# Four consecutive graph nodes on one SBUF partition, in a four-layer graph network on eight cores

## The chip, the cores and the metric

One Trainium2 chip, eight cores; each core computes one of the eight graphs of the batch, alone and with its own copy of the weights. The time is the device time of the slowest core, in microseconds (us). The kernel before took 206.93 us (median of 3 runs, 206.62 to 211.42).

## The reference, cut to what matters

`x` is [8, 1024, 256] and `adj` [8, 1024, 1024], both f32. Four layers stand in a row, each after a layer norm and a ReLU, and each adds to `x`:

```python
h = relu(layernorm(x))
x = x + L0(h, adj)   # weight = adj * exp(q @ k.T); weight / weight.sum(2) @ v
h = relu(layernorm(x))
x = x + L1(h, adj)   # (adj @ h) @ w
h = relu(layernorm(x))
x = x + L2(h, adj)   # relu([h, adj @ h / max(deg, eps)] @ W.T)
h = relu(layernorm(x))
x = x + L3(h, adj)   # alpha = adj * exp(leaky_relu(sj + si)); T = alpha / alpha.sum(-1)
                     # relu(h @ Wk0 + T h @ Wk1 + T T h @ Wk2 + biases)
```

The order in which the 1024 nodes of a graph are handled is free, as long as the rows of `x`, both sides of `adj` and the rows of the output follow the same one.

## The kernel before, in words

The host passes the adjacency transposed (`adjT`), so that a row of it belongs to the node that is summed over and a column to the node that receives. The 1024 nodes are eight tiles of 128 (NB = 8): tile j holds nodes 128 j to 128 j + 127, one on each partition. The columns are worked on in two chunks of 512 (CH), each of four tiles (BPC = 4). f32 products on TensorE are made of three matmuls on halves of the numbers ("hi", a rounded copy made by ScalarE, and "lo", what is left, a subtraction on VectorE); `three` (L948) issues them, and the split copies are made on the two engines all the time.

Every engine goes through a list that was written out by hand, in which a letter is a step and a number its tile (FIRST_PE, FIRST_ACT, FIRST_DVE and FIRST_POOL for layer 0, and more for the others). The steps that the change and the prediction touch:

- Loads. SyncE's queue issues the four loads of `x` (`load_x`, L291: two tiles each, so per partition two rows of 1 KB that lie 128 rows apart), then wv, adjacency piece 0, wv3, a bias row, and adjacency pieces 1 to 7 (`load_adj`, L299: for two node tiles and one chunk of columns, two runs of 2 KB per partition). ScalarE's queue issues `small` (5.5 KB of biases), `wk` and `wq` (L461 to L463).
- First steps on TensorE: matmuls on zeros while the loads run ("w"), T0 and T1 (`tr`, L954: a tile of h transposed), M0 and M1 (`m_product`, L919: wk transposed times wq, which waits for both loads), T2, b0 (`column`, L926: wq times the key bias, read from `small`), T3, b1, sums of biases, u0 to u3 (L1128), J0 (`pj`, L974: h times wv, which waits for the split copies of wv), T4, J1, T5, S0, T6, and so on.
- GpSimd's list starts N0 N1 W0 N2 N3: the root of the variance for tile pairs 0 and 1 (`rstds_first`, L396), the split of wv (`split_weights`, L420, L431 and L432), then the roots for pairs 2 and 3. ScalarE's normalisation of tile 4 (`norm`, L465) and with it T4 wait for N2.
- Layer 0 works on 16 pieces t of 128 x 512: S (scores, TensorE), E (exp, ScalarE, L574), M (times the adjacency, VectorE, `product`, L815), P (hi copy, ScalarE, L580), L (lo, VectorE, L827), W (weighted sum, TensorE, `weigh`, L1086). Three buffers for these pieces turn round. Between them lie A0 to A7: the hi copy of an adjacency piece (`adj_hi`, ScalarE, L545, 128 x 1024) and its lo (`split_adj`, VectorE, L836), which layers 1 and 2 use.
- The first half of layer 3 does the same with 16 pieces and reloaded adjacency: exp on ScalarE (L601), `product3` on VectorE (L839, instruction L847), hi copies (L607), lo (L855), and `weighed` on TensorE (L1165), in eight steps V0 to V7 of two pieces each.
- The output is stored in four parts (STORES: tiles 0 to 3, 4 and 5, 6, 7), each when its last tile is done.

## Time and profile before

| what | us |
|---|---|
| median of 3 runs | 206.93 |
| the profiled execution: its own time | 207.23 |
| its span on the slowest core (core 3), first to last instruction | 205.4 |
| spans of all eight cores | 203.4 to 205.4 |
| around the span (207.23 less 205.4) | 1.8 |

The time is the span of the slowest core and some 1.8 us around it, so what shortens or lengthens the span of the slowest core does the same to the time. TensorE is busy nearly all of the span, and its steps stand in a fixed order. So a step on another engine costs time only where TensorE comes to its result before it is there; otherwise it is covered. Starts are in us from the first instruction. An engine's instructions follow each other before the end of the one in front is reported, so that starts of neighbours can lie closer than the durations.

### The profile page before, as it was taken

The page shows a single profiled execution, that of the slowest core. Times are in us where ns is not written, and L with a number is a line of the kernel's source. Part 1 is how long each engine was busy: PE and PEld are TensorE (multiplying, and loading weights), DVE is VectorE, ACT ScalarE, POOL GpSimd, SP SyncE. Part 2 cuts the span into 40 slices and gives each one's busy share as a digit, 9 for nine tenths or more (in the row PEclk, how much of TensorE's full clock was granted, in tenths as well). Part 3 has the DMA queues.
Part 4 walks back from the last instruction along what each step waited for, and adds up shares of the span by engine and source line. Part 5 has one row for each costly group of instructions (what it writes and reads, how often), then busy time and mean ns, then how long its engine had stood idle before and what let it go on. Part 6 is the DMA issues. An engine that isn't in the chain of part 4 may idle for free.

```text
span 205.4 us, 3549 instructions; the slowest of 8 cores (203.4 to 205.4 us)
## 1 busy us (share of the span) xinstructions
PE 199.1 (97%) x1298; PEld 181.7 (88%) x1298; DVE 132.0 (64%) x320; ACT 99.0 (48%) x219; POOL 61.0 (30%) x113
## 2 busy tenths in 40 slices
PE   7897999999999999999999999999999999999993
PEld 7896889999999988889889999999989999988883
DVE  2595676596794968427583213988669899530972
ACT  2335847754568912521745220348799995130000
POOL 1135920000075004864369500754000000077000
PEclk9999999999999999999999999999999999999999
DMA  5989824000000272690030023000210000000041
GB/s 102 252 211 214 275 102 102 5 0 0 3 2 0 52 256 78 155 329 28 0 104 2 3 53 151 0 5 0 55 45 7 0 5 0 0 3 0 0 153 51
DMA packets 9456, 14.38 MB, mean 70 GB/s; under 512 B 728, under 2 KB 4448, under 8 KB 9440
## 3 DMA queue, kind: packets, MB, share of 16 engines
q1 hardware_dynamic: 8752, 13.64, 23.3%
q10 hardware_dynamic: 688, 0.53, 1.4%
q8 instruction: 10, 0.16, 0.3%
q14 instruction: 6, 0.05, 0.1%
HBM read 13.11 MB, written 1.05 MB: 69 GB/s over the span
## 4 chain that ended last, share of the span: by engine, by line
PE 86%; POOL 2%; DVE 1%; ACT 1%; issue 1%; POOLq 0%; DVEq 0%; ACTq 0%
PE ps L950 25%; PE ps L951 25%; PE ps L952 24%; PE ps L1046 6%; PE ps L1048 3%; PE ps L971 2%; POOL rstd L379 1%; ACT t_hi L554 1%; ACT h L476 1%; PE ps L935 0%; POOL nmr L381 0%; POOL rstd L401 0%; DVE u L767 0%; DVE u L800 0%; DVE bn L662 0%
## 5 line engine op out<-in xcount | busy, mean ns | idle before, releaser
L476 ACT ACTIVATE h<-x,nmr,rstd 128x256 f32<-128x256 f32 x24 | 14.4, 614 | 26.1 <-POOL nmr L381 26.1
L377 POOL TENSOR_SCALAR ve<-mv 128x1 f32<-128x1 f32 x24 | 5.3, 219 | 71.3 <-DVE mv L664 70.1
L950 PE MATMUL ps<-r,a_hi 128*128 128x258 f32 (+1 forms) x72 | 20.7, 288 | 0.0
L951 PE MATMUL ps<-r,a_hi 128*128 128x256 f32 x72 | 20.4, 283 | 0.0
L952 PE MATMUL ps<-r,a_lo 128*128 128x258 f32 (+1 forms) x72 | 20.3, 281 | 0.0
L1046 PE MATMUL ps<-r,a_hi 128*128 128x512 f32 x56 | 19.7, 395 | 0.0
L951 PE MATMUL ps<-r,p_hi 128*128 128x256 f32 x64 | 18.1, 284 | 0.0
L950 PE MATMUL ps<-r_hi,a_hi 128*128 128x258 f32 x64 | 18.1, 282 | 0.0
L950 PE MATMUL ps<-r,p_hi 128*128 128x258 f32 x64 | 18.0, 282 | 0.0
L952 PE MATMUL ps<-r_hi,a_lo 128*128 128x258 f32 x64 | 18.0, 282 | 0.0
L952 PE MATMUL ps<-r,p_lo 128*128 128x258 f32 x64 | 18.0, 282 | 0.0
L951 PE MATMUL ps<-r_lo,a_hi 128*128 128x256 f32 x64 | 18.0, 281 | 0.0
L1048 PE MATMUL ps<-r,a_lo 128*128 128x256 f32 x56 | 15.7, 281 | 0.0
L822 DVE TENSOR_TENSOR p_work<-p_work,adj_in 128x512 f32<-128x512 f32 x16 | 10.8, 688 | 6.8 <-ACT p_work L574 6.6
L379 POOL TENSOR_TENSOR rstd<-ve,minus_half 128x1 f32<-128x1 f32 x24 | 14.3, 598 | 2.0
L574 ACT ACTIVATE p_work<-ps,g 128x512 f32<-128x512 f32 x16 | 10.9, 687 | 7.5 <-PE ps L952 7.5
L393 POOL TENSOR_TENSOR r<-terms,r 128x256 fp32r<-128x256 f32 x4 | 2.9, 728 | 37.3 <-ACT r L618 37.3
L952 PEld LDWEIGHTS ps<-r,a_lo 128*128 128x128 f32 x72 | 13.7, 190 | 0.0
L951 PEld LDWEIGHTS ps<-r,a_hi 128*128 128x128 f32 x72 | 13.7, 190 | 0.0
L950 PEld LDWEIGHTS ps<-r,a_hi 128*128 128x128 f32 x72 | 13.6, 189 | 0.1
L580 ACT CAST p_hi<-p_work 128x512 fp32r<-128x512 f32 x16 | 9.7, 620 | 6.8 <-DVE p_work L822 6.8
L1046 PEld LDWEIGHTS ps<-r,a_hi 128*128 128x128 f32 x56 | 10.6, 189 | 2.4
(153 smaller groups left out, 624.0 us busy)
## 6 DMA issues: line engine op xcount, KB each, us to landing
adj_in<-adjT_dram SPq DMA_DIRECT2D x13, 512.0 KB, 12.8
x_in<-x_dram SPq DMA_DIRECT2D x4, 256.0 KB, 7.9
adj_x<-adjT_dram SPq DMA_DIRECT2D x2, 512.0 KB, 9.3
w_raw<-w_dram SPq DMA_DIRECT2D x1, 512.0 KB, 6.4
wk_raw<-wk_dram SPq DMA_DIRECT2D x1, 512.0 KB, 8.2
adj_m<-adjT_dram SPq DMA_DIRECT2D x1, 512.0 KB, 9.6
si<-si_row SPq DMA_DIRECT2D x2, 256.0 KB, 3.3
out_dram<-x SPq DMA_DIRECT2D x1, 512.0 KB, 3.4
```

Of the source, the lines that this page charges most:

```text
L377: gp.tensor_scalar(ve[:, j:j + 1], mv[:, j, 1:2], LN_EPS, 1.0, ALU.add, ALU.mult).then_inc(ve_done, 1)
L379: gp.tensor_tensor(rstd[:, j:j + 1], ve[:, j:j + 1], minus_half[:], ALU.pow).then_inc(rstd_done, 1)
L476: sc.activation(h[:, (q - 1) % HRING], src[:, j], ACT.Relu, bias=nmr[:, j:j + 1], scale=rstd[:, j:j + 1]).then_inc(h_done, 1)
L574: sc.activation(p_work[:, t % RING], ps[:, S_BANK + t % 2], ACT.Exp, bias=g[:, m:m + 1]).then_inc(exp_done, 1)
L580: sc.copy(p_hi[:, t % RING], p_work[:, t % RING]).then_inc(phi_done, 1)
L822: ve_.tensor_tensor(p_work[:, t % RING], p_work[:, t % RING], adj, ALU.mult).then_inc(mul_done, 1)
L950: mm(out, a_hi_, b_hi, start=first, stop=False)
L951: mm(out[:, 0:b_lo.shape[-1]], a_hi_, b_lo, start=False, stop=False)
L952: return mm(out, a_lo_, b_hi, start=False, stop=last)
L971: last = nc.tensor.transpose(ps[:, tr_bank(l, j), blk(fb)], h[:, q % HRING, blk(fb)], ident[:])
L1046: mm(ps[:, bank].rearrange("p (s d) -> p s d", s=2), left, r0[:, m, :, 0:D], start=m == 0, stop=False)
L1048: last = mm(ps[:, bank, 0:D], a_lo[:, m, blk(j)], r_hi[k][:, m, 0:D], start=False, stop=m == NB - 1)
```

## The change

Node order. Chunk c (512 nodes) now lies as p x 4: node 512 c + 4 p + a is on partition p of tile 4 c + a, so that a partition holds four consecutive nodes. A load of `x` takes, per partition, two consecutive rows, one run of 2 KB. The adjacency's rows are taken in the same order: still two runs of 2 KB per partition and piece, now of neighbouring rows. The output is stored in the same order, with runs of 4, 2, 1 and 1 KB in the four parts, where all were of 1 KB.

Columns. In memory the 512 columns of a chunk of adjacency lie in node order, (p a), while h and all results have them in tile order, (a p). The instructions that read a loaded adjacency piece put it right: they read it with every fourth element following (16 bytes apart, four sweeps of 128) and write their result without gaps. These are the 16 products of layer 0, the eight hi copies and eight lo subtractions of the adjacency, and the 16 products of layer 3. Their count and number of elements stay.

Weights. The rows of wk and wq lie in pairs on a partition (`rows`), in runs of 2 KB and a little more. The product of the two sums over these rows, so its order is free; the key bias that meets wq in `column` must have the same order. It is loaded once more for that, as `bk_rows`, in two DMAs of 128 single elements on ScalarE's queue behind wq, and b0 and b1 wait for these instead of for `small`.

```diff
         def load_x(queue, k):
-            n = slice(2 * k, 2 * k + 2)
-            queue.dma_start(x_in[:, n], x_d.rearrange("(j p) d -> p j d", p=P)[:, n]).then_inc(x_first[k], 16)
+            a = slice(2 * k % BPC, 2 * k % BPC + 2)
+            queue.dma_start(x_in[:, 2 * k:2 * k + 2], tiles(x_d)[:, 2 * k // BPC, a]).then_inc(x_first[k], 16)
+        def rows(w):
+            return w.rearrange("(p a) n -> p a n", p=P)
+        def tiles(t):
+            return t.rearrange("(c p a) d -> p c a d", p=P, a=BPC)
+        def by_place(a):
+            return a.rearrange("q (p a) -> q a p", a=BPC) if len(a.shape) == 2 else \
+                a.rearrange("q m (p a) -> q m a p", a=BPC)
+        def placed(a):
+            return a.rearrange("q (a p) -> q a p", a=BPC) if len(a.shape) == 2 else \
+                a.rearrange("q m (a p) -> q m a p", a=BPC)
...
-                src = adjT_d.rearrange("(a m p) n -> a p m n", m=2, p=P)[pair_of][:, :, chunk(c)]
+                m = slice(2 * pair_of % BPC, 2 * pair_of % BPC + 2)
+                src = tiles(adjT_d)[:, 2 * pair_of // BPC, m, chunk(c)]
...
-            act.dma_start(wk_raw[:], halves(Wk_d)).then_inc(qk_loaded, 16)
-            act.dma_start(wq_raw[:], halves(Wq_bq_d)).then_inc(qk_loaded, 16)
+            act.dma_start(wk_raw[:], rows(Wk_d)).then_inc(qk_loaded, 16)
+            act.dma_start(wq_raw[:], rows(Wq_bq_d)).then_inc(qk_loaded, 16)
+            for b in range(FB):
+                k = slice(b * P // FB, (b + 1) * P // FB)
+                act.dma_start(bk_rows[k].unsqueeze(2), small_d[:, FB + b:FB + b + 1].rearrange("(p a) o -> p a o", a=FB),
+                              allow_slow_non_contiguous=True).then_inc(bk_loaded, 16)
...
-                sc.copy(a_hi[:, mb, n], adj_at(v)).then_inc(ahi_done, 1)
+                sc.copy(placed(a_hi[:, mb, n]), by_place(adj_at(v))).then_inc(ahi_done, 1)
...
-                ve_.tensor_tensor(p_work[:, t % RING], p_work[:, t % RING], adj, ALU.mult).then_inc(mul_done, 1)
+                p = placed(p_work[:, t % RING])
+                ve_.tensor_tensor(p, p, adj, ALU.mult).then_inc(mul_done, 1)
...
-                ve_.tensor_tensor(a_lo[:, mb, n], adj_at(v), a_hi[:, mb, n].bitcast(F32),
+                ve_.tensor_tensor(placed(a_lo[:, mb, n]), by_place(adj_at(v)), placed(a_hi[:, mb, n].bitcast(F32)),
...
+                    w = placed(a_work[:, m, n])
+                    ve_.scalar_tensor_tensor(out=w, in0=w, scalar=esj[:, m:m + 1],
+                                             in1=by_place(adj_at(NV + v)[:, m - mb.start]), op0=ALU.max,
...
             def column(k, fb):
-                w, vec = ((wq_raw, bk_raw.unsqueeze(1)), (wv3_raw, aw_raw))[k]
-                pe.wait_ge(small_loaded, 16)
-                if k == 1:
+                w, vec = ((wq_raw, bk_rows[:].unsqueeze(1)), (wv3_raw, aw_raw))[k]
+                if k == 0:
+                    pe.wait_ge(bk_loaded, 16 * FB)
+                else:
+                    pe.wait_ge(small_loaded, 16)
```

(`product` takes `adj = by_place(adj_at(t // 2)[:, t % 2])`; in the output's store `tiles(out_d)` takes the place of the old order in the same way.)

No list of steps changes; on TensorE, VectorE, GpSimd and SyncE every instruction keeps its place. ScalarE's row at the start of the program was this (the number behind DMA is what its target has, partitions first):

```order
L461 DMA small<-small_dram 128x11
L462 DMA wk_raw<-wk_dram 128x2x256
L463 DMA wq_raw<-wq_bq_dram 128x2x257
L476 ACT_TABLE_LOAD
L476 ACTIVATE h<-x_in,nmr,rstd 128x256 x2
```

and is now this (lines of the changed kernel):

```order
L482 DMA small<-small_dram 128x11
L483 DMA wk_raw<-wk_dram 128x512
L484 DMA wq_raw<-wq_bq_dram 128x514
L487 DMA bk_rows<-small_dram 64x2x1 x2
L501 ACT_TABLE_LOAD
L501 ACTIVATE h<-x_in,nmr,rstd 128x256 x2
```

The two loads of `bk_rows` stand between wq's load and the table load, and the targets of wk and wq are filled in one run per partition instead of two.

## Rows read from the trace of the kernel before

**Rows 1.** The page: busy time by engine; data rate in 40 slices of 5.1 us.
```profile
PE 199.1 (97%) x1298; PEld 181.7 (88%) x1298; DVE 132.0 (64%) x320; ACT 99.0 (48%) x219; POOL 61.0 (30%) x113
...
GB/s 102 252 211 214 275 102 102 5 0 0 3 2 0 52 256 78 155 329 28 0 104 2 3 53 151 0 5 0 55 45 7 0 5 0 0 3 0 0 153 51
```
**Rows 2.** Spans of three of the eight cores, with the granted TensorE clock.
```profile
core 3: 205.4 us, clock 0.999
core 4: 204.4 us, clock 1.000
...
core 6: 203.4 us, clock 1.000
```
**Rows 3.** Core 3, timeline of TensorE: start, duration, what; idle before and releaser.
```profile
11.97 0.51 PE L935 MATMUL ps<-small,wq_raw 128*128 128x1 f32 x4
...
18.14 0.44 PE L971 MATMUL ps<-ident,h 128*128 128x128 f32 x2 [0.82 <-ACT h L476]
...
19.78 0.44 PE L971 MATMUL ps<-ident,h 128*128 128x128 f32 x2 [0.48 <-ACT h L476]
```
**Rows 4.** Core 3, timeline of GpSimd.
```profile
14.35 0.61 POOL L431 CAST wv_hi<-wv_raw 128x512 fp32r<-128x512 f32 x1 [2.90 <-DMA wv_raw<-wvT_dram]
15.04 1.23 POOL L432 TENSOR_TENSOR wv_lo<-wv_raw,wv_hi 128x512 fp32r<-128x512 f32 x1
16.40 0.69 POOL L401 TENSOR_TENSOR rstd<-ve,minus_half 128x2 f32<-128x2 f32 x1
```
**Rows 5.** Core 6, timeline of GpSimd.
```profile
12.20 0.61 POOL L431 CAST wv_hi<-wv_raw 128x512 fp32r<-128x512 f32 x1 [1.64 <-DMA wv_raw<-wvT_dram]
```
**Rows 6.** Core 4, timelines of GpSimd and of TensorE.
```profile
11.82 0.61 POOL L431 CAST wv_hi<-wv_raw 128x512 fp32r<-128x512 f32 x1 [1.64 <-DMA wv_raw<-wvT_dram]
...
10.27 2.00 PE L923 MATMUL ps<-wq_raw,wk_raw 128*128 128x257 f32 x8 [1.35 <-DMA wq_raw<-wq_bq_dram]
```
**Rows 7.** Core 3, windows: length; busy PE, PEld, DVE, ACT, POOL; clock; DMA share; GB/s.
```profile
2.00:8.00 6.00, 5.87 (x30) 5.66 (x29) 1.69 (x9) 1.65 (x2) 0.91 (x2) 1.00 0.88 191
20.00:24.00 4.00, 4.00 (x27) 3.45 (x26) 2.93 (x11) 3.10 (x9) 3.52 (x6) 1.00 0.99 339
```
**Rows 8.** DMA issues: queue, count, KB each, us from issue to landing.
```profile
wq_raw<-wq_bq_dram ACTq DMA_DIRECT2D x1, 257.0 KB, 7.9
...
small<-small_dram ACTq DMA_DIRECT2D x1, 5.5 KB, 3.7
```
**Rows 9.** Core 3, timeline of ScalarE and its queue at the start.
```profile
1.70 0.49 ACTq L463 DMA_DIRECT2D wq_raw<-wq_bq_dram  x1
2.22 1.28 ACT L476 ACT_TABLE_LOAD   x1 [2.22 <-issue]
7.64 1.09 ACT L476 ACTIVATE h<-x_in,nmr,rstd 128x256 f32<-128x256 f32 x2 [4.14 <-POOL nmr L405]
```
**Rows 10.** Groups by line and form: busy us, mean ns of one, idle before.
```profile
L822 DVE TENSOR_TENSOR p_work<-p_work,adj_in 128x512 f32<-128x512 f32 x16 | 10.8, 688 | 6.8 <-ACT p_work L574 6.6
L836 DVE TENSOR_TENSOR a_lo<-adj_in,a_hi 128x1024 fp32r<-128x1024 f32 x8 | 9.9, 1234 | 0.5 <-ACT a_hi L545 0.5
...
L545 ACT CAST a_hi<-adj_in 128x1024 fp32r<-128x1024 f32 x8 | 8.3, 1048 | 0.0
...
L847 DVE SCALAR_TENSOR_TENSOR a_work<-a_work,esj,adj_in 128x512 f32<-128x512 f32 x10 | 6.9, 747 | 1.4 <-ACT a_work L601 1.4
...
L778 DVE SCALAR_TENSOR_TENSOR den<-esi,ps 128x2 f32<-128x2 f32 x2 | 0.3, 156 | 2.5 <-PE ps L952 2.5
...
L778 DVE SCALAR_TENSOR_TENSOR den<-esi,ps 128x4 f32<-128x4 f32 x1 | 0.2, 162 | 0.3 <-PE ps L952 0.3
...
L650 DVE MEMSET r<- 128x8 f32 x1 | 0.1, 65 | 0.0
...
L653 DVE MEMSET wv_hi<- 128x4 f32 x1 | 0.1, 62 | 0.1
```
**Rows 11.** Core 3, windows over the pieces of layer 0 and of layer 3.
```profile
29.00:74.20 45.20, 45.20 (x289) 41.07 (x288) 34.91 (x64) 30.01 (x50) 6.70 (x12) 1.00 0.13 31
...
151.60:175.70 24.10, 24.10 (x184) 23.19 (x183) 22.11 (x31) 21.05 (x35) 0.00 (x0) 1.00 0.04 12
```

More of the change, by code:

```diff
@@ L127, in gnn_program @@
         ab_raw = small[:, 5 * FB:5 * FB + 1]
+        bk_rows = at("bk_rows", [P, FB], F32, 23 * KB + 64)
         bb = at("bb", [P, 2, FB], F32, 23 * KB + 160)
@@ L176, in gnn_program @@
         ps = ctx.enter_context(nc.psum_tensor("ps", [P, 8, CH], F32))
+        bk_loaded = sem("bk_loaded")
         qk_loaded, small_loaded, wv_loaded, wv3_loaded, bv_loaded, w_more_loaded = (
@@ L347, in store @@
                 sp.wait_ge(out_done, end)
-                sp.dma_start(out_d.rearrange("(j p) d -> p j d", p=P)[:, j:end],
-                             x[:, j:end]).then_inc(stored, 16)
+                a = slice(j % BPC, (end - 1) % BPC + 1)
+                sp.dma_start(tiles(out_d)[:, j // BPC, a], x[:, j:end]).then_inc(stored, 16)
             load_x(sp, 0)
@@ L817, in product @@
                 c, m = divmod(t, NB)
-                adj = adj_at(t // 2)[:, t % 2]
+                adj = by_place(adj_at(t // 2)[:, t % 2])
                 if t % 2 == 0:
@@ L846, in product3 @@
                     dve.wait_ge(e3_done, 2 * v + m - mb.start + 1)
-                    ve_.scalar_tensor_tensor(out=a_work[:, m, n], in0=a_work[:, m, n], scalar=esj[:, m:m + 1],
-                                             in1=adj_at(NV + v)[:, m - mb.start], op0=ALU.max,
+                    w = placed(a_work[:, m, n])
+                    ve_.scalar_tensor_tensor(out=w, in0=w, scalar=esj[:, m:m + 1],
+                                             in1=by_place(adj_at(NV + v)[:, m - mb.start]), op0=ALU.max,
                                              op1=ALU.mult).then_inc(mul3_done, 1)
```

## The prediction

> **What bounds the kernel now.** I read the page's busy times first: TensorE is busy in 199.1 of 205.4 us [rows 1]. Some 6 us of idle time are all that better loads could give back, and a delay on another engine matters only where TensorE has to wait for it. Then the spans of the cores: 203.4 to 205.4 us, core 3 the longest [rows 2]. As every core does the same work, something early must set them apart. Core 3's timeline of TensorE shows where: it stops 0.82 us ahead of T4 at 18.14 and 0.48 us ahead of T5 at 19.78, both for a normalised tile of ScalarE [rows 3]. The row of GpSimd says why that tile is late. GpSimd sits idle for 2.90 us until wv lands at 14.3, splits wv until 16.3, and only then, at 16.40, takes the roots for tiles 4 and 5 [rows 4]. On core 6 the same split begins at 12.20 instead of 14.35 [rows 5]: 2.15 us earlier, and its span is 2.0 us shorter [rows 2]. So on the cores where wv comes late, its landing is paid for nearly one to one. On core 4 wv is there at 11.8, but the matmuls M0 begin at 10.27 only after 1.35 us of waiting for wq [rows 6], and its span is 204.4 us. Both gates are loads, and both are what the change speeds up.
>
> The rest of the span is TensorE's work. In the windows over layer 0's pieces and layer 3's it is busy all the time, 45.20 of 45.20 us and 24.10 of 24.10 [rows 11]. VectorE stands close behind it there, busy for 34.9 and 22.1 us. That is where the change adds something to the reading of each element.
>
> **The change part by part.**
>
> *Loads of x, wk, wq.* The bytes stay: four times 256 KB of x, 256 KB of wk, 257 KB of wq, 1.57 MB together, all queued ahead of wv or beside it. Their runs go from 1 KB to 2 KB. Between 2 and 8 us, when nearly all runs are of 1 KB, the DMA engines move 191 GB/s at a share of 0.88; between 20 and 24 us, when adjacency comes in runs of 2 KB, 339 GB/s at 0.99 [rows 7]. For each busy second that is 217 against 342 GB/s, and 1.57 MB take 7.2 or 4.6 us: 2.6 us less at most. But the early window also holds the start of the loads, and the page's slices differ less: 252 GB/s in the second, 275 in the fifth [rows 1], 6.2 or 5.7 us, 0.5 us less. I take 1.0 us earlier for wv and somewhat less for wq. The bounds are 0 (if the memory and not the run's length sets the pace) and 2.6.
>
> *What that gives.* wv 1.0 us earlier on core 3 moves W0, N2, the tile and T4 by 1.0 us, as core 6 shows. What is late next is J0, in front of T4, which no load holds on this core. The idle time to be had in front of T4 and T5 is 0.82 + 0.48 = 1.3 us, so more than 1.3 us can't come back at this place. Core 4 needs wq earlier and gets it. I take 1.0 us off the slowest core's span, with bounds 0 and 1.3.
>
> *Two more DMAs on ScalarE's queue.* Issuing wq took 0.49 us, so two issues move the table load from 2.22 to about 3.2; it ends at 4.5, and ScalarE's first work is at 7.64 after 4.14 us of idle [rows 9]. That idle time hides it; without it the two would cost 1.0 us.
>
> *The wait of b0 and b1 for bk_rows.* It lands behind wq, at 1.70 + 7.9 = 9.6 before the change [rows 8, 9]. The DMA that is nearest to it is `small`, 128 short runs, landed 3.7 us after its issue [rows 8]; bk_rows is issued at 2.2 and 2.7, so by itself it would land at 6.4, and behind wq a little after 9.6. b0 stands at 11.97 [rows 3]. Behind b0 on TensorE stand T3, b1, u0 and all the rest. The margin is 2.4 us; I take nothing. The other end: if each of the two takes as long behind wq as `small` took from its issue, the second lands at 9.6 + 2 x 3.7 = 17.0 and costs 5 us.
>
> *Adjacency and output loads.* The same bytes in the same runs of 2 KB, from other rows. I take nothing. The last store, which ends the program, is still one of 128 KB in runs of 1 KB.
>
> *Reading every fourth element.* This is the open price. It falls on 16 products at 688 ns, 8 lo subtractions at 1234, 16 products of layer 3 at 747 (VectorE) and 8 hi copies at 1048 (ScalarE) [rows 10]. Between the 512 and 1024 element forms, (1234 - 688) / 512 = 1.07 ns go by per element. The trace shows no long read with gaps; the nearest rows are short. Eight elements written over 1 KB apart take 65 ns, four in pairs 62 [rows 10]: 0.75 ns for one more, no price. Four elements read far apart in PSUM take 162 ns and two 156 [rows 10]: 3.0 ns for one more, nearly three times 1.07. So the ends are no price at all and 1.9 ns per element. I take no price, as the memsets touch the same memory by the same engine, while the other pair reads PSUM and rests on a difference of 6 ns. Below nothing I see no reason: fewer bytes are not read.
>
> *Sum.* 207.23 us of the profiled execution, less 1.0 us at the start, no other term: 206.2. The median of the runs lies 0.3 us below the profiled execution; so 205.9 us, with 205.3 to 207.2 as this case's own range (1.3 us gained and a little more from wq, or nothing gained and a bk_rows that comes slightly late).
>
> **The rivals.**
>
> *Rival 1, slower: each gapped element costs VectorE a second step.* The price is then 1.07 ns per element: 0.55 us for a product, 1.1 us for a lo subtraction. In layer 3's window 16 products add 8.8 us to a VectorE that is idle for 24.1 - 22.1 = 2.0 us [rows 11]. At least 6.8 us stick out, and TensorE, whose V steps wait for the lo halves, stands for them. In layer 0's window 16 products and the 7 subtractions in it add 8.8 + 7.6 = 16.4 us to 45.2 - 34.9 = 10.3 us of idle time: 6.1 us stick out. (ScalarE gets 8 x 0.86 = 6.9 us more and has 15.2 us idle there; covered.) The time is 205.9 + 6.8 + 6.1 = 218.8 us, 219. As the waits can't all be filled, a few us more are possible, and at the far price of 1.9 ns per element about twice the loss. It begins to decide at 2.0 / 16 = 0.12 us per product, a quarter of a nanosecond per element. For it: the pair of 156 and 162 ns. Against it: the memsets.
>
> The Trainium skill speaks for rival 1: "Advanced Engine Details and Errata", section "Memory Cachelines", says that SBUF is read in lines of 16 bytes, that full speed needs at least two hits on a line, and that a new line with each access is slower. Four f32 are 16 bytes, so here each element would be on a line of its own. By that rule the time would be rival 1's; no run here shows such a read yet, and on account of it I give this rival more than the memsets alone would.
>
> *Rival 2, slower or about the same: half that price.* Layer 3's window gets 4.4 us against 2.0 idle, 2.4 stick out; in layer 0's window 8.2 us fit into 10.3, but not into each wait, and I take 2 us of them as lost. 205.9 + 2.4 + 2 = 210.3 us; it may lie on either side of 2%.
>
> *Rival 3, no change: the loads don't come sooner.* If eight cores that load at once are held by the memory, the runs' length gives nothing: 206.9 us. For it: core 3 moves 191 GB/s in a window in which the DMA engines are busy for only 0.88, so something else already holds them. Against it: rows 7, late against early. If bk_rows lands after 12 us, this becomes 207 to 212.
>
> *Faster by over 2%* (4.1 us) is hardly possible: of the 6.3 us in which TensorE is idle [rows 1], the two stops that loads set on core 3 are 1.3 us.
>
> **How the numbers follow.** The forecast (no price, 1.0 us gained) gets 0.42, rival 1 0.34, rival 2 0.14, rival 3 0.08; 0.02 are left for faster by over 2%. About 2% is what a measurement of this kernel can tell from no change. Slower by over 2% (above 211.1) holds rival 1 and 0.07 of rival 2, with 0.01 of rival 3: 0.42. Within 2% holds the forecast, the other half of rival 2 and the rest of rival 3: 0.56. The time is the likeliest case's, 205.9 us. The range from 205.2 to 220.5 takes in both signs: it leaves out the upper part of rival 1 and a larger gain at the start, together about 0.2. Beside it stands the forecast's own range of 205.3 to 207.2.
>
> **What would show it.** In the changed kernel's profile, the mean of the products in layer 0 (688 ns), of the lo subtractions (1234), of layer 3's products (747) and of the hi copies (1048) settles the price directly: unchanged, and the forecast stands; near 1240, 2330, 1300 and 1900, and it is rival 1. The split of wv on GpSimd should begin near 13.3 on a core like core 3, and TensorE's stops ahead of T4 and T5 should shrink to 0.3 us together. b0 should not be named as waiting for bk_rows. In the windows over layers 0 and 3 TensorE should be busy without a gap; gaps that end at p_lo or a_lo would make the prediction wrong.

## The result, and the profile after

The changed kernel takes 217.39 us (median of 4 runs, 216.68 to 218.2) where the kernel before, beside it, took 206.99. The ratio is 1.0502 with a 95% interval of 1.045 to 1.0554: slower by 5%, 10.4 us. The forecast was 205.9 us; rival 1 had 219. Executions that a lower granted clock on part of the chip makes over 1.5% longer, as one of 211.42 us among the four of the kernel before, are left out of the ratios and of the times in the experiments. A span that is compared with another below is the median over the four cores of a die, 214.7 us for the changed kernel on both.

The page of the changed kernel (core 4, 215.0 us), busy times and the chain of work that ended last:

```profile
PE 202.4 (94%) x1298; PEld 181.4 (84%) x1298; DVE 150.0 (70%) x320; ACT 107.2 (50%) x219; POOL 62.1 (29%) x113
...
PE 55%; DVE 25%; ACT 6%; issue 5%; DMA 4%; POOL 4%; ACTq 0%; DVEq 0%; POOLq 0%
```

As many instructions as before [rows 1], but VectorE is busy for 18 us more and ScalarE for 8 us more, and VectorE now holds a quarter of the chain that sets the end. On the slowest core the span grew from 205.4 to 215.0 us; for TensorE 6.3 us of that are idle time and 3.3 us are busy time, for the same 1298 instructions. Which instructions grew on the other two engines shows in the groups by line and form, core 4, first of VectorE:

```profile
L848 DVE TENSOR_TENSOR p_work<-p_work,adj_in 128x512 f32<-128x512 f32 x16 | 17.1, 1086 | 4.0 <-ACT p_work L599 4.0
L862 DVE TENSOR_TENSOR a_lo<-adj_in,a_hi 128x1024 fp32r<-128x1024 f32 x8 | 16.8, 2095 | 1.8 <-ACT a_hi L570 1.8
L874 DVE SCALAR_TENSOR_TENSOR a_work<-a_work,esj,adj_in 128x512 f32<-128x512 f32 x10 | 10.9, 1147 | 1.4 <-ACT a_work L626 1.4
...
L882 DVE TENSOR_TENSOR a_lo<-a_work,a_hi 128x1024 fp32r<-128x1024 f32 x8 | 9.7, 1226 | 0.2 <-ACT a_hi L632 0.2
```

and of ScalarE:

```profile
L570 ACT CAST a_hi<-adj_in 128x1024 fp32r<-128x1024 f32 x8 | 16.4, 2066 | 0.0
...
L632 ACT CAST a_hi<-a_work 128x1024 fp32r<-128x1024 f32 x8 | 8.4, 1048 | 4.5 <-DVE a_work L874 4.5
```

Read them in pairs. L862 and L882 are the same subtraction of 1024 elements; L862 reads adjacency with gaps and takes 2095 ns, L882 reads without and takes 1226. L570 and L632 are the same copy, 2066 against 1048. Against before [rows 10] a product went from 688 to 1086 ns (+0.78 ns per element), a product of layer 3 from 747 to 1147 (+0.78), a lo subtraction from 1234 to 2095 (+0.84), a hi copy from 1048 to 2066 (+0.99). Each instruction that reads with gaps costs between 1.5 and 2 times what it did; those beside them that read without gaps are where they were.

Where that meets TensorE, the windows of core 4 from the first product to the last lo half of layer 0 and of layer 3, and the early loads (length; busy PE, PEld, DVE, ACT, POOL; clock; DMA share; GB/s):

```profile
27.50:82.30 54.80, 49.92 (x304) 42.52 (x303) 47.59 (x65) 36.87 (x50) 8.47 (x12) 1.00 0.17 50
157.10:186.00 28.90, 26.18 (x192) 24.31 (x190) 28.53 (x31) 21.34 (x35) 0.00 (x0) 1.00 0.05 10
...
2.00:8.00 6.00, 6.00 (x33) 5.92 (x33) 2.45 (x11) 2.38 (x3) 0.91 (x2) 1.00 0.97 232
```

In layer 3 VectorE is busy for 28.53 of 28.90 us: it is the bound now, and TensorE, which was busy all the time [rows 11], is idle for 2.7 us. In layer 0 VectorE is busy for 47.6 of 54.8 us and TensorE idle for 4.9. The idle time has names; TensorE's timeline, first in layer 0 and then in layer 3 (idle before and releaser in brackets):

```profile
35.47 0.50 PE L979 MATMUL ps<-ht_hi,t_hi 128*128 128x512 f32 x1 [0.84 <-ACT p_work L599]
...
47.77 0.39 PE L979 MATMUL ps<-r,p_hi 128*128 128x258 f32 x1 [0.90 <-DVE p_lo L853]
...
62.70 0.50 PE L979 MATMUL ps<-ht_hi,t_hi 128*128 128x512 f32 x1 [0.54 <-ACT p_work L599]
...
66.45 0.39 PE L979 MATMUL ps<-r,p_hi 128*128 128x258 f32 x1 [0.74 <-DVE p_lo L853]
...
78.92 0.47 PE L979 MATMUL ps<-a_hi,r_hi 128*128 128x512 f32 x1 [1.61 <-DVE r_lo L766]
...
169.41 0.36 PE L979 MATMUL ps<-r_hi,a_hi 128*128 128x258 f32 x1 [0.67 <-DVE a_lo L882]
...
176.36 0.39 PE L979 MATMUL ps<-r_hi,a_hi 128*128 128x258 f32 x1 [1.00 <-ACT terms L637]
...
183.03 0.36 PE L979 MATMUL ps<-r_hi,a_hi 128*128 128x258 f32 x1 [0.67 <-DVE a_lo L882]
```

In layer 0 TensorE stands twice for the lo half of a piece (`p_lo`), twice for an exp of ScalarE, and once, behind the last pieces, for a lo half of layer 1 (`r_lo`) that VectorE makes after them. In layer 3 it stands for lo halves and once for a copy of ScalarE. The lo half of layer 3 (L882) reads without gaps and is not slower; it comes late because VectorE has gapped products in front of it, as its timeline shows:

```profile
163.74 4.39 DVE L874 SCALAR_TENSOR_TENSOR a_work<-a_work,esj,adj_x 128x512 f32<-128x512 f32 x4
168.02 2.44 DVE L882 TENSOR_TENSOR a_lo<-a_work,a_hi 128x1024 fp32r<-128x1024 f32 x2
```

Did the loads become quicker? The rate doesn't show it. In the early window core 4 moves 232 GB/s, where it moved 207 before; over the eight cores the median is 221 against 208, but it is 222 in the run with the gaps alone (below), which has the loads of the kernel before. The landing of wv does show it. GpSimd's split of wv begins between 10.7 and 12.2 us on the eight cores, in the median at 11.3, where it began between 11.5 and 14.35, in the median at 12.5 (12.3 in the run with the gaps alone). Core 3, the latest before at 14.35 [rows 4], gained most, and core 4, which was early at 11.82 [rows 6], nothing; core 3 and core 4 now:

```profile
11.52 0.61 POOL L452 CAST wv_hi<-wv_raw 128x512 fp32r<-128x512 f32 x1 [0.72 <-DMA wv_raw<-wvT_dram]
```

```profile
12.08 0.61 POOL L452 CAST wv_hi<-wv_raw 128x512 fp32r<-128x512 f32 x1 [1.33 <-DMA wv_raw<-wvT_dram]
```

On no core does TensorE stop any more ahead of T4 and T5, where before it stood there for 0.3 to 1.3 us on six of the eight. The spans lie closer together, 214.1 to 215.0 us, than before [rows 2].

### The profile page after: what moved, and what is told of

Its sections match the earlier page's. It is cut to its first block, busy times and chain, and to the rows that moved or that the text cites. A ratio compares the mean times of both kernels' runs of the same rounds, so it can differ in the third digit from the quotient of the medians.

```text
span 215.0 us, 3551 instructions; the slowest of 8 cores (214.1 to 215.0 us)
## 1 busy us (share of the span) xinstructions
PE 202.4 (94%) x1298; PEld 181.4 (84%) x1298; DVE 150.0 (70%) x320; ACT 107.2 (50%) x219; POOL 62.1 (29%) x113
## 4 chain that ended last, share of the span: by engine, by line
PE 55%; DVE 25%; ACT 6%; issue 5%; DMA 4%; POOL 4%; ACTq 0%; DVEq 0%; POOLq 0%
PE ps L979 15%; PE ps L980 14%; PE ps L981 14%; DVE a_work L874 8%; PE ps L1075 6%; DVE a_lo L862 5%; DVE p_work L848 4%; DMA wq_raw<-wq_bq_dram 4%; PE ps L1077 3%; PE ps L1000 2%; DVE a_lo L882 2%; POOL rstd L400 2%; DVE p_lo L853 2%; ACT p_work L599 2%; ACT a_hi L570 1%
## 5 line engine op out<-in xcount | busy, mean ns | idle before, releaser
L398 POOL TENSOR_SCALAR ve<-mv 128x1 f32<-128x1 f32 x24 | 6.0, 252 | 76.9 <-DVE mv L689 75.8
L979 PE MATMUL ps<-r,p_hi 128*128 128x258 f32 x64 | 18.7, 292 | 1.8 <-DVE p_lo L853 1.6
L848 DVE TENSOR_TENSOR p_work<-p_work,adj_in 128x512 f32<-128x512 f32 x16 | 17.1, 1086 | 4.0 <-ACT p_work L599 4.0
L980 PE MATMUL ps<-r,p_hi 128*128 128x256 f32 x64 | 18.1, 283 | 0.0
L981 PE MATMUL ps<-r_hi,a_lo 128*128 128x258 f32 x64 | 18.1, 282 | 0.0
L862 DVE TENSOR_TENSOR a_lo<-adj_in,a_hi 128x1024 fp32r<-128x1024 f32 x8 | 16.8, 2095 | 1.8 <-ACT a_hi L570 1.8
L570 ACT CAST a_hi<-adj_in 128x1024 fp32r<-128x1024 f32 x8 | 16.4, 2066 | 0.0
L605 ACT CAST p_hi<-p_work 128x512 fp32r<-128x512 f32 x16 | 9.9, 625 | 12.2 <-DVE p_work L848 12.2
L979 PEld LDWEIGHTS ps<-r,p_hi 128*128 128x128 f32 x64 | 12.1, 189 | 3.9 <-DVE p_lo L853 3.8
L979 PEld LDWEIGHTS ps<-r_hi,a_hi 128*128 128x128 f32 x64 | 12.1, 188 | 3.8 <-issue 2.5
L979 PE MATMUL ps<-a_hi,r_hi 128*128 128x512 f32 x32 | 12.8, 401 | 1.6 <-DVE r_lo L766 1.6
## 6 DMA issues: line engine op xcount, KB each, us to landing
adj_m<-adjT_dram SPq DMA_DIRECT2D x1, 512.0 KB, 10.7
```

Source lines behind the costliest of these rows:

```text
L570: sc.copy(placed(a_hi[:, mb, n]), by_place(adj_at(v))).then_inc(ahi_done, 1)
L605: sc.copy(p_hi[:, t % RING], p_work[:, t % RING]).then_inc(phi_done, 1)
L848: ve_.tensor_tensor(p, p, adj, ALU.mult).then_inc(mul_done, 1)
L862: ve_.tensor_tensor(placed(a_lo[:, mb, n]), by_place(adj_at(v)), placed(a_hi[:, mb, n].bitcast(F32)), ALU.subtract).then_inc(alo_done, 1)
L979: mm(out, a_hi_, b_hi, start=first, stop=False)
L980: mm(out[:, 0:b_lo.shape[-1]], a_hi_, b_lo, start=False, stop=False)
```

## The experiments

Theory A: the gapped reads are the whole loss, through VectorE's sum of work. Rivals: B, ScalarE's hi copies are; C, another part of the change is (the wait for `bk_rows`, the rows from other places).

### All reads without gaps

```diff
-                adj = by_place(adj_at(t // 2)[:, t % 2])
+                adj = adj_at(t // 2)[:, t % 2]
...
+    adjT = adjT.reshape(CORES, N, 2, P, BPC).swapaxes(3, 4).reshape(CORES, N, N)
```

> The changed kernel with all reads of the adjacency without gaps: the host lays the columns of the transposed adjacency in tile order, so nothing has to be put right on the chip, and the node order, the loads of x, wk, wq and bk_rows stay as changed. Theory A (the gapped reads are the whole loss, the loads give a gain): from tile T6's transposition to the end the changed kernel took 195.5 us where the kernel before took 183.9 on every core; without those 11.6 us the time is 217.4 - 11.6 = 205.8 us, between 205.0 and 206.5, a gain of 0.5 to 1.0% on the kernel before; the products of layer 0 are back at 688 ns, the hi copies at 1048. Theory C (the loss is something else of the change: the wait of b0 for bk_rows, the adjacency's rows from other places, the stores): 214 us or more, with the durations back all the same.

Measured: 206.8 us (205.94 to 208.51, 10 runs), ratio 0.9973 (0.9934 to 1.0011). Core by core the dies are at 204.3 and 204.2; products 688, hi copies 1051. So the whole loss goes with the gaps. The gain of the loads, 0.3%, is half of what was expected and can't be told from nothing here.

### The gaps alone, on the kernel before

```diff
+                adj = by_place(adj_at(t // 2)[:, t % 2])
...
+                p = placed(p_work[:, t % RING])
+                ve_.tensor_tensor(p, p, adj, ALU.mult).then_inc(mul_done, 1)
...
+    adjT = adjT.reshape(CORES, N, 2, BPC, P).swapaxes(3, 4).reshape(CORES, N, N)
```

> The kernel before, with its node order and its loads, but with the columns laid by the host so that the same 48 instructions must read every fourth element. Theory A: 207.0 + 11.6 = 218.6 us, between 217.5 and 220; products 1086 ns, lo subtractions 2095, layer 3's products 1147, hi copies 2066 as in the changed kernel. Theory C: 207 to 209 us. If the loads of the change give nothing, this one comes out equal to the changed kernel, 217.4; if they give what the early timeline says, it is 1 to 2 us above it.

Measured: 218.1 us, ratio 1.0504 (1.0446 to 1.0563), the ratio of the changed kernel. Products 1078, lo subtractions 2013, hi copies 2064 ns. Theory C falls: without any of the change's loads the loss is the same.

### Layer 3's products without gaps

```diff
-                    w = placed(a_work[:, m, n])
+                    w = a_work[:, m, n]
...
-                                             in1=by_place(adj_at(NV + v)[:, m - mb.start]), op0=ALU.max,
+                                             in1=adj_at(NV + v)[:, m - mb.start], op0=ALU.max,
```

> The changed kernel with the 16 products of layer 3 reading without gaps (their columns are then in another order than the rest, so layer 3's weights are other numbers); all else as changed. Theory A: VectorE was busy for 28.5 of 28.9 us in that window, and the stretch from layer 3's first product to the end took 4.1 us more than before; without the 16 x 0.40 us it falls back to 77.9 - 4.1 us, so 217.4 - 4.1 = 213.3 us, between 212.8 and 213.8. Theory B (ScalarE's hi copies of the adjacency set the loss, in layer 0 alone): 217 us.

Measured: 214.3 us (213.3 to 215.7, 3 runs), ratio 1.0332 (1.0234 to 1.0429). This misses the 213.3 by 1.0. The miss goes with the start: in two of the three, and in the profiled execution of 217.0 us, one core had a mean granted clock of 0.992 or less; the one execution without such a core took 213.3 us. In the profiled one it is core 4, where b0 waits 1.47 us for `bk_rows` until 13.35 and the window from 14.20 to 20.90 has a clock of 0.50; its span is 215.2 us. The other seven have 210.6 to 211.5, and the median of cores 0 to 3 is 210.7: 4.0 us less than 214.7, as expected (4.1).

### The adjacency pieces without gaps, and the hi copies alone

```diff
-                sc.copy(placed(a_hi[:, mb, n]), by_place(adj_at(v))).then_inc(ahi_done, 1)
+                sc.copy(a_hi[:, mb, n], adj_at(v)).then_inc(ahi_done, 1)
...
-                ve_.tensor_tensor(placed(a_lo[:, mb, n]), by_place(adj_at(v)), placed(a_hi[:, mb, n].bitcast(F32)),
+                ve_.tensor_tensor(a_lo[:, mb, n], adj_at(v), a_hi[:, mb, n].bitcast(F32),
```

> The changed kernel with the eight hi copies and the eight lo subtractions of adjacency pieces reading without gaps (layers 1 and 2 then work on columns in another order); the products of layers 0 and 3 stay gapped. Theory A, as a sum of VectorE's work: in layer 0's stretch VectorE keeps 16 x 0.40 = 6.4 us more, which fits into the 10.4 us of idle time that it had there, not into each wait; of the 7.5 us lost in layer 0 some 6 come back: 211.4 us, between 210 and 212.5. Theory A2 (layer 0 loses by the chain of each piece, in which only the products stand: scores, exp, product, hi, lo): the copies and subtractions beside the chain matter little, 215 to 217 us. Theory B (ScalarE's hi copies): 210, as ScalarE loses its 8.1 us too; the run of the copies alone will part B from A.

> The changed kernel with only ScalarE's eight hi copies of adjacency pieces reading without gaps; VectorE's subtractions and products stay gapped (the lo halves are then taken against other columns, so layers 1 and 2 get other numbers). The run with copies and subtractions both plain brought 4.2 us back. Theory A (VectorE's sum of work decides): ScalarE still has 15 us idle in layer 0, so its copies are covered; nothing or up to 0.7 us comes back, 216.7 to 217.4. Theory B (ScalarE's copies decide, because exps and hi copies of the scores stand behind them): most of the 4.2 us come back, 213.2 to 214.5.

The second run has only the first of the two edits. (Its halves still add up to the adjacency, as each lo half is taken against the hi half in its place; the expectation was wrong to say that numbers change.)

Measured: both edits 212.7 us (212.7 to 213.7, 3 runs; ratio 1.0271, 1.0172 to 1.037), dies at 210.4 and 210.6; hi copies alone 217.04 us (ratio 1.0483, 1.0451 to 1.0516), dies at 213.5 and 213.7. So the pieces are worth 4.2 us, of which ScalarE's copies bring 1.1 by themselves and VectorE's subtractions the rest by difference. Theory B falls. But 212.7 lies above the 211.4 that the sum of work gave, and a little outside its 210 to 212.5: with the pieces plain, VectorE's 6.4 us more fit into its idle time in layer 0 by the sum, and yet layer 0's products cost some 2.3 us (210.5 less 4.0 for layer 3 is 206.5, against 204.2 with no gap). The stops that TensorE has left in layer 0 there (core 7) are both for the lo half of a piece:

```profile
45.98 0.39 PE L979 MATMUL ps<-r,p_hi 128*128 128x258 f32 x1 [0.29 <-DVE p_lo L853]
...
63.87 0.39 PE L979 MATMUL ps<-r,p_hi 128*128 128x258 f32 x1 [0.68 <-DVE p_lo L853]
```

So the chain of a piece (scores, exp, product, hi, lo) has a share, and A2 is a part of the truth.

The whole, in spans: 214.7 - 204.2 = 10.5 us = 4.0 (layer 3's products) + 4.2 (pieces) + 2.3 (layer 0's products). The last term is what is left over: no run has layer 0's products alone without gaps. The split holds to about half a microsecond; the same medians over all the runs, and not the profiled ones alone, give 3.6, 4.2 and 2.9.

### Which gaps cost

```diff
+                    sweeps = adj_at(t // 2).rearrange("q m (s p) -> q (m s) p", p=P)[:, t % 2::2]
+                    ve_.tensor_tensor(blocks_of(p), blocks_of(p), sweeps, ALU.mult).then_inc(mul_done, 1)
...
+                    ve_.tensor_tensor(in_line(p, 2), in_line(p, 2), every(plain, 2), ALU.mult).then_inc(mul_done, 1)
...
+                    ve_.tensor_tensor(in_line(p, 8), in_line(p, 8), every(plain, 8), ALU.mult).then_inc(mul_done, 1)
...
+                    ve_.tensor_tensor(every(p_hi[:, t % RING], 4), in_line(p, 4), in_line(plain, 4), ALU.mult).then_inc(mul_done, 1)
```

> A measurement of prices, not of a time: the changed kernel with its adjacency reads replaced by others of the same count of elements (all orders of columns are then mixed, so the output is of no use). Products of 512: four sweeps of 128 neighbours that lie 1 KB apart; every 2nd element; every 8th; plain reads with the result written to every 4th place. Products of layer 3: every 16th; both inputs every 4th; both inputs and the output every 4th; the other input alone every 4th. Hi copies of 1024: every 2nd, every 8th, written to every 4th place, every 16th. Lo subtractions: both inputs every 4th, output alone, all three, one input every 16th. Known: plain 688, 747, 1048, 1234 ns; one input every 4th 1086, 1147, 2066, 2095. Theory L (an element costs extra when it is on a 16-byte line of its own): sweeps and every 2nd element cost nothing, 688 and 1048; every 8th and 16th cost what every 4th does, 1086, 1147, 2066, 2095. The Trainium skill states the rule of L in Advanced Engine Details and Errata, section Memory Cachelines. Theory D (the price grows with the distance): every 2nd some 820, every 8th and 16th far above 1086. Theory S (the sweeps, not the step, cost): the plain sweeps take 1086 too. Written gaps: 688 if a write pays nothing, as the memsets say, 1086 if it pays as a read does. Two gapped inputs: 1147 if both are fetched side by side, 1550 if one after the other.

VectorE's groups by line and form, core 3 (the diff shows the products of layer 0; the other forms are made in the same way). L869 are the four sweeps of neighbours, L871 every 2nd, L873 every 8th, L875 gaps in the result alone; L912 every 16th, L918 both inputs and the output every 4th, L921 the other input alone; L891 two gapped inputs, L893 the output alone:

```profile
L873 DVE TENSOR_TENSOR p_work<-p_work,adj_in 128x512 f32<-128x512 f32 x4 | 4.7, 1185 | 0.0
L891 DVE TENSOR_TENSOR a_lo<-adj_in,a_hi 128x1024 fp32r<-128x1024 f32 x2 | 4.6, 2324 | 0.5 <-ACT a_hi L584 0.5
L875 DVE TENSOR_TENSOR p_hi<-p_work,adj_in 128x512 fp32r<-128x512 f32 x4 | 4.4, 1095 | 0.7 <-ACT p_work L619 0.7
...
L893 DVE TENSOR_TENSOR a_lo<-adj_in,a_hi 128x1024 fp32r<-128x1024 f32 x2 | 4.1, 2040 | 0.4 <-ACT a_hi L586 0.4
...
L918 DVE SCALAR_TENSOR_TENSOR a_work<-a_work,esj,adj_in 128x512 f32<-128x512 f32 x3 | 3.6, 1185 | 0.0
L921 DVE SCALAR_TENSOR_TENSOR a_hi<-a_work,esj,adj_in 128x512 fp32r<-128x512 f32 x3 | 3.4, 1128 | 0.0
L871 DVE TENSOR_TENSOR p_work<-p_work,adj_in 128x512 f32<-128x512 f32 x4 | 2.8, 695 | 3.3 <-ACT p_work L619 3.3
L869 DVE TENSOR_TENSOR p_work<-p_work,adj_in 128x512 f32<-128x512 f32 x4 | 2.8, 688 | 0.5 <-ACT p_work L619 0.4
...
L912 DVE SCALAR_TENSOR_TENSOR a_work<-a_work,esj,adj_in 128x512 f32<-128x512 f32 x2 | 2.3, 1135 | 1.4 <-ACT a_work L646 1.4
```

ScalarE's hi copies: L584 every 2nd, L586 every 8th, L588 gaps in the result, L590 every 16th:

```profile
L586 ACT CAST a_hi<-adj_in 128x1024 fp32r<-128x1024 f32 x2 | 4.5, 2256 | 0.0
L588 ACT CAST a_hi<-adj_in 128x1024 fp32r<-128x1024 f32 x2 | 4.2, 2086 | 0.0
L590 ACT CAST a_hi<-adj_in 128x1024 fp32r<-128x1024 f32 x2 | 4.1, 2060 | 0.0
L584 ACT CAST a_hi<-adj_in 128x1024 fp32r<-128x1024 f32 x2 | 2.2, 1117 | 0.0
```

Four sweeps cost nothing (688), so it is the step and not the shape of the read: theory S falls. Every 2nd element costs a product nothing (695) and a copy 0.07 us. Every 4th, 8th and 16th cost about the same (1086, 1185, and 1135 for every 16th in layer 3): theory D, by which the price grows with distance, falls, and theory L stands, that an f32 costs extra when no neighbour on its 16 bytes is read with it. Written gaps cost what read gaps do (1095; 2040). Two or three gapped streams in one instruction cost about what one does (1143 and 1185 against 1147; 2324 and 2062 against 2095). The rule that the prediction weighed on rival 1's side, in the Trainium skill's Advanced Engine Details and Errata, section Memory Cachelines, agrees with these rows: two f32 on each 16 bytes keep the full pace, 688 and 695 ns, and one does not.

### Why the memsets of the prediction showed nothing

```diff
+            probe(ve_.memset(scratch[:, 0:512], 0.5))
+            probe(ve_.memset(scratch[:, 0:2048:4], 0.5))
...
+            probe(ve_.tensor_copy(target[:, 0:512], scratch[:, 0:512]))
+            probe(ve_.tensor_copy(target[:, 0:512], scratch[:, 0:1024:2]))
+            probe(ve_.tensor_copy(target[:, 0:512], scratch[:, 0:1536:3]))
+            probe(ve_.tensor_copy(target[:, 0:512], scratch[:, 0:2048:4]))
```

> A measurement of the rows that led the prediction wrong, by itself: the kernel before with 16 short instructions more at VectorE's start, on memory that is not in use yet (the output stays). Memsets of 512, 64 and 8 elements, without gaps and with every 4th place written (the 8 lie 1 KB apart, as in the row of the prediction); copies of 512 elements that read every one, every 2nd, 3rd and 4th, of 64 and of 8 that read every one and every 4th (the 8 lie 1 KB apart). Theory K (the memset of 8 was too short to show it: at 0.8 ns more per element it would show 6 ns, and the fixed time covers that): the memset of 512 with gaps takes some 0.3 to 0.5 us more than the one without, the one of 64 some 50 ns more, the one of 8 the same. Theory N (a memset with gaps pays nothing at any length, only instructions that read do): all three pairs of memsets are equal, and the copies of 512 still part. For every 3rd element, 12 bytes apart, three of four elements stand on a new 16-byte line: between the price of every 2nd and every 4th if a line is what is paid.

VectorE's groups, core 3. L668 and L669 are the memsets of 512 without and with gaps, L674 to L677 the copies of every one, 2nd, 3rd and 4th:

```profile
L677 DVE COPY p_work<-x 128x512 f32<-128x512 f32 x1 | 0.6, 617 | 0.0
L676 DVE COPY p_work<-x 128x512 f32<-128x512 f32 x1 | 0.5, 504 | 0.0
...
L668 DVE MEMSET x<- 128x512 f32 x1 | 0.5, 485 | 0.2 <-DVE p_work L667 0.2
L669 DVE MEMSET x<- 128x512 f32 x1 | 0.5, 485 | 0.6 <-DVE x L668 0.6
L674 DVE COPY p_work<-x 128x512 f32<-128x512 f32 x1 | 0.4, 428 | 0.0
L675 DVE COPY p_work<-x 128x512 f32<-128x512 f32 x1 | 0.4, 426 | 0.0
```

Theory N: a memset pays nothing for gaps at any length (485 and 485 ns; 112 and 112 for 64, 65 and 65 for 8), while a copy of the same 512 elements goes 428, 426, 504, 617 for every one, 2nd, 3rd and 4th. The memset was not too short, it was another kind of instruction: it reads nothing, and its writes kept their pace, though those of a product did not (1095). Copies of 64 elements still show a price, 195 and 216 ns, 0.33 ns for each element against 0.37 at 512; copies of 8 don't, 171 and 172. And the copy's 0.37 ns is half of the product's 0.78: the price goes with the kind of instruction, and why is not shown.

### Could TensorE take the gap?

```diff
+                        h_, l_ = (every(w[:, db, chunk(c)], BPC) for w in (ht_hi, ht_lo))
...
+                    k = fourth(j) if c else blk(j)
+                    last = three(ps[:, ACC_BANK[L0][n], 0:RW], p_hi[:, t % RING, k], p_lo[:, t % RING, k],
```

> A measurement of where a gapped read could stand without a price: TensorE. The changed kernel, in which the scores of pieces t = 0, 4, 8, 12 read their moving 512 columns 16 bytes apart, those of t = 2, 6, 10, 14 read them 512 bytes apart, the others as they were; and the weighted sums of pieces 8 to 15 load their 128 left columns 16 bytes apart, those of 0 to 7 as they were (columns are then mixed, the output is of no use). Known: a score matmul of 512 columns takes 390 to 400 ns, a weight load 190. [...] I expect no price for the loads (their 190 ns stand beside matmuls of 290) and give even chances for the moving columns.

TensorE's timeline on core 3: a weighted sum with plain left columns, a gapped score matmul and a plain one, and a weighted sum with gapped left columns:

```profile
33.70 0.29 PE L988 MATMUL ps<-r,p_hi 128*128 128x256 f32 x1
...
36.85 0.65 PE L1129 MATMUL ps<-ht_lo,t_hi 128*128 128x512 f32 x1
...
38.72 0.39 PE L1129 MATMUL ps<-ht_lo,t_hi 128*128 128x512 f32 x1
```

```profile
62.12 0.40 PE L988 MATMUL ps<-r,p_hi 128*128 128x256 f32 x1
```

No: neighbouring score matmuls start 0.46 us apart with gaps and 0.23 without; the weighted sums 0.23 to 0.24 apart with gapped loads (each 0.33 us) and 0.12 without. Both double, and the run as a whole took 230.0 us. Of the even chances for the moving columns the one with a price came true, and the expectation of no price for the loads was wrong.

### Two nodes on a partition, with and without bk_rows

Two consecutive nodes on a partition need a step of 8 bytes only, and x comes in runs of 2 KB all the same.

```diff
-            return t.rearrange("(c p a) d -> p c a d", p=P, a=BPC)
+            return t.rearrange("(c p a) d -> p c a d", p=P, a=2)
...
-            return a.rearrange("q (p a) -> q a p", a=BPC) if len(a.shape) == 2 else \
+            return a.rearrange("q (p a) -> q a p", a=2) if len(a.shape) == 2 else \
...
+        def col_place(j):
+            return j // BPC * BPC + 2 * (j % 2) + j % BPC // 2
+        def cblk(j):
+            return blk(col_place(j))
...
-                    last = three(ps[:, ACC_BANK[L0][n], 0:RW], p_hi[:, t % RING, blk(j)], p_lo[:, t % RING, blk(j)],
+                    last = three(ps[:, ACC_BANK[L0][n], 0:RW], p_hi[:, t % RING, cblk(j)], p_lo[:, t % RING, cblk(j)],
```

> The change with two consecutive nodes on a partition in place of four: x still comes in runs of 2 KB, wk, wq and bk_rows as changed, and the columns are put right by reading every 2nd element, 8 bytes apart, in the same 48 instructions; the tiles of a chunk then stand in another order among the columns, which TensorE's reads of scores and of left operands follow. Theory L: an 8-byte step finds two elements on each 16-byte line and costs nothing; the time is that of the kernel with plain reads, 206.8 us, between 205.5 and 207.5. Theory D: a third of the price, some 2 to 4 us of it late, 208 to 211 us. Theory S, or a price for any gap: 217 us.

Measured: 209.51 us (208.77 to 210.58), ratio 1.0134 (1.0083 to 1.0185): 7.9 us of the loss are gone, but it lies above the 207.5 that theory L gave at most. The groups by line say that nearly all of the gaps' price is gone, core 3 (a lo subtraction is up from 1234 to 1293, a copy on ScalarE from 1048 to 1136):

```profile
L859 DVE TENSOR_TENSOR p_work<-p_work,adj_in 128x512 f32<-128x512 f32 x16 | 10.8, 688 | 6.8 <-ACT p_work L610 6.6
```

What is left is at the start. Core 7, the longest at 207.0 us: TensorE's timeline, then windows (columns as above):

```profile
13.94 0.60 PE L975 MATMUL ps<-bk_rows,wq_raw 128*128 128x1 f32 x4 [2.17 <-DMA bk_rows<-small_dram]
```

```profile
14.00:15.70 1.70, 1.70 (x16) 1.70 (x17) 0.33 (x2) 0.49 (x3) 1.47 (x2) 1.00 0.85 222
15.80:19.10 3.30, 3.30 (x18) 3.30 (x17) 0.88 (x6) 0.84 (x4) 1.96 (x5) 0.50 0.96 271
19.20:22.00 2.80, 2.80 (x25) 2.79 (x24) 1.81 (x4) 2.53 (x6) 1.32 (x2) 1.00 0.98 350
```

b0 waits 2.17 us for `bk_rows`, and after that the granted clock is 0.50 in the window from 15.80 to 19.10. So the wait that the prediction took as hidden is paid, and the clock behind it. To test it, the biases were laid in the order of the paired rows inside `small` (by the host, which lays them out in any case), so that b0 needs no second load:

```diff
-                act.dma_start(bk_rows[k].unsqueeze(2), small_d[:, FB + b:FB + b + 1].rearrange("(p a) o -> p a o", a=FB),
-                              allow_slow_non_contiguous=True).then_inc(bk_loaded, 16)
...
-                w, vec = ((wq_raw, bk_rows[:].unsqueeze(1)), (wv3_raw, aw_raw))[k]
+                w, vec = ((wq_raw, bk_raw.unsqueeze(1)), (wv3_raw, aw_raw))[k]
```

> The pairs kernel without bk_rows: the host lays the query and key biases in the order of the paired rows inside small, so b0 and b1 read small again and wait for no late DMA; x, wk and wq still come in runs of 2 KB, every 2nd element is read. Theory W (the wait of b0 for bk_rows, which the prediction took as free, is what the pairs kernel lost: on its longest core bk_rows landed at 13.9, TensorE stood 2.17 us, and its granted clock was 0.5 for the 3.41 us from 15.74 on): without it no core shows a clock under 0.998, T6 stands between 19.5 and 20.5 on all cores, and with the 183.8 us from T6 to the end the span is 203.5 to 204.5, the time 205.3 to 206.3 us, 0.5% under the kernel before (0.992 to 0.998). Theory X (the pairs kernel loses by its loads' order or the tile order, not by the wait): 208 to 210 us again.

> The changed kernel without bk_rows in the same way (biases in the order of the paired rows inside small); four nodes on a partition, every 4th element read. Theory W: in the changed kernel bk_rows landed at 10.7 to 12.0 and b0 stands at 11.1 to 11.6, so on two cores T3 came up to 0.9 us late, and in two of its four runs one core had a granted clock of 0.99 and a span of 1.3 us more; 0.5 to 1.0 us come back: 216.4 to 216.9 us, ratio 1.045. If the wait costs nothing, as the prediction had it, 217.4.

Measured: pairs 206.09 us (205.83 to 207.39, 12 runs), ratio 0.997 (0.995 to 0.999), better than both kernels, if by little. Theory W holds for the pairs; its detail that no core would show a lower clock does not. In the profiled run core 3 has 0.992: TensorE stands 1.53 us at 8.3 for a tile of ScalarE and 0.64 us at 14.05 for `wm_lo` (the lo half of the product of M0 and M1), and from 14.8 to 18.1 its clock is 0.50. In the 12 runs the time is 205.8 to 206.1 where every core is above 0.995 and 207.0 to 207.4 where one is at 0.991 or 0.992: such a stretch costs about 1 us. What brings it on stays open: core 1 of the same profiled run stood 1.99 us at 8.5 and 0.39 at 14.03 and kept the full clock.

The changed kernel with four nodes and without `bk_rows` takes 218.48 us, ratio 1.0548 (1.0519 to 1.0577): the expected 0.5 to 1.0 us did not come back. Its longest core, too, has a stretch at the lower clock without any `bk_rows` (mean 0.991, span 216.6 us, the other seven 214.1 to 215.0). So of the changed kernel's loss the wait is no part that can be measured. It is not bound to two nodes either: the run with layer 3's products plain has four, and there `bk_rows` came at 13.3 on one core; in the changed kernel's profile it came between 10.7 and 12.0. What decides when it lands stays open.

### The loads alone

```diff
+            act.dma_start(wk_raw[:], Wk_d.rearrange("(p a) n -> p a n", p=P)).then_inc(qk_loaded, 16)
+            act.dma_start(wq_raw[:], Wq_bq_d.rearrange("(p a) n -> p a n", p=P)).then_inc(qk_loaded, 16)
```

> The kernel before with wk and wq alone in paired rows (runs of 2 KB), the biases in small in that order; x, the node order and all reads as before. If the runs' length of these 0.5 MB brings wq and wv sooner: wv some 0.3 us, wq some 0.5 us, 206.4 to 206.7 us; if the loads' pace is not set by the run's length, 207.0.

> The pairs kernel with wk, wq and the biases as in the kernel before: x alone in runs of 2 KB, every 2nd element read. If the 1 MB of x brings wv sooner by two thirds of the gain: 206.0 to 206.5 us; with no gain, 207.0. Its hi copies (1117 against 1048 ns) and lo subtractions (1293 against 1234) of every 2nd element stay covered in layer 0, where TensorE kept its 44.6 us from the first weighted sum to the last.

Measured: wk and wq in pairs alone 207.29 us, ratio 1.0008 (0.9992 to 1.0024); x in runs of 2 KB alone 206.57 us, ratio 0.9984 (0.9965 to 1.0002). With both it was 0.997. GpSimd's split of wv begins in the median at 11.5 us with x alone and at 13.1 with the weights alone, against 12.5 before, so it is x that brings wv sooner. The weights alone give nothing that can be measured, x at most 0.35%, and that can't be told from nothing.

## Why the prediction was wrong

- **Reading every fourth element: the step that failed.** "I take no price" went by the memset rows [rows 10] and by the reason that they "touch the same memory by the same engine". The price is 0.78 to 0.84 ns per element on VectorE and 0.99 on ScalarE, and it is the whole loss (all reads plain 0.9973, gaps alone 1.0504). The memsets were no neighbour of a product: a memset of 512 with gaps takes 485 ns like one without. The other end of the bound, 1.9 ns per element, was too high; the reads lay between.
- **Rival 1's mechanism happened, its sum was right by two errors that cancel, which is luck.** It had 1.07 ns for each element; measured 0.78. In layer 3's window the sum of work then holds nearly: 16 x 0.40 = 6.4 us, less 2.0 us of idle time, 4.4; the plain products gave 4.0 back (6.8 had been worked out). In layer 0 the same sum gives 16 x 0.40 + 7 x 0.86 - 10.3 = 2.1 us, and 6.5 us were lost (6.1 had been worked out with the higher price). The idle time there could not be filled: TensorE came to lo halves and to exps before they were there (3.0 us in the four stops within the pieces, 1.6 us behind them), though VectorE had 7 us to spare.
- **ScalarE covered: nearly.** Its eight copies had 15.2 us of idle time to go into and 8.1 us to place; the copies alone still cost 1.1 us.
- **Loads 1.0 us: the sign was right where it can be measured, the size about half.** The reading of rows 7, that runs of 2 KB are what makes the late window faster, fails: with runs of 2 KB the early window moves 201 to 232 GB/s on the eight cores, not 339, and with the loads of before 191 to 248 (the run with the gaps alone). Plain pairs without `bk_rows` gain 0.2 to 1.0 us (ratio 0.995 to 0.999), and four nodes with plain reads 0.3% that can't be told from nothing. wv did come sooner, but the slowest core then waits at another place: b0 for `bk_rows`, u0 for `wm_lo`.
- **The wait of b0 for bk_rows.** In the changed kernel b0 waits 0.60 us on core 0 at 12.05 and not on core 4; without that load the time did not fall. For the changed kernel's time, taking it as hidden did no harm that can be measured. As a margin of 2.4 us it was too sure: in other runs with the same load b0 waited 1.47 and 2.17 us, and the pairs kernel lost 3.4 us with it (209.5 against 206.1, from two sets of runs; the ratios' intervals are apart).
- **The signposts.** The durations of the four groups told at once that there is a price; on VectorE 1086, 2095 and 1147 ns lie between no price and rival 1's 1240, 2330 and 1300, at about three quarters of its price, and the hi copies with 2066 above its 1900. The split of wv on core 3 came at 11.5 and not at 13.3, and the stops ahead of T4 and T5 were gone and not 0.3 us.

## What to carry to other kernels

Bound the price of an access pattern by rows of the same kind of instruction (here a memset said nothing of a read, 8 elements little of 512, and a copy had half of a product's price), and if there is none, give the dear end the weight that its price has. When a layout makes the DMA's runs longer, look at what it does to the step of every reader: two f32 per 16 bytes were all but free on VectorE here, one per 16 bytes was not, so two nodes on a partition got the same 2 KB runs that four did. Sum an engine's added work over a stretch only where that engine is close to always busy; where the work hangs on a chain through three engines, much less of its idle time can be used than the sum says.

## What the runs showed of the hardware that had not been expected

- A gap is paid once per instruction, not once per stream: one gapped input 1147 ns, both inputs 1143, both inputs and the output 1185. Reads and writes cost alike (1086 and 1095), except in a memset, where writes with gaps cost nothing.
- From 16 bytes on the distance matters little: every 4th and 8th f32 take 1086 and 1185 ns, and in layer 3 every 4th and 16th 1147 and 1135. Every 3rd, 12 bytes apart, lies between: a copy of 512 takes 426, 504 and 617 ns for every 2nd, 3rd and 4th.
- TensorE doubles too: moving columns 16 bytes apart go at 0.46 us per 512 and not 0.23, weights 16 bytes apart at 0.33 us per load and not 0.19, and the matmuls of 256 columns that use them start 0.23 us apart and not 0.12. Moving columns read 512 bytes apart (four sweeping together, pieces 2, 6, 10, 14) cost only a fifth, 0.28 us.
- A core on which TensorE stood for one to two microseconds between 6 and 14 us sometimes got a granted clock of 0.50 (1.2 of 2.4 GHz) soon after: from 15.8 to 19.1 in the pairs kernel, after 2.17 us up to 13.94; from 14.8 to 18.1 in the one without `bk_rows`, after 1.53 us up to 8.3 and 0.64 up to 14.05. Others with such a stop kept the full clock, as core 4 before with 1.35 us [rows 6] and core 1 without `bk_rows` with 1.99. So the stop alone does not decide it, and what does stays open. As the time is that of the slowest of eight cores, one of them is enough.
